# Second attention: the second pair's probability-value product behind the second scores and the values' projection

### Which function is being tuned?

```python
q = (text_hidden @ Wq).reshape(B, T_text, N_HEADS, HEAD_DIM).transpose(0, 2, 1, 3)
k = (vision_tokens @ Wk).reshape(B, T_vis, N_KV_HEADS, HEAD_DIM).transpose(0, 2, 1, 3)
v = (vision_tokens @ Wv).reshape(B, T_vis, N_KV_HEADS, HEAD_DIM).transpose(0, 2, 1, 3)
k = jnp.repeat(k, GROUPS, axis=1)
v = jnp.repeat(v, GROUPS, axis=1)
scores = jnp.einsum('bhtd,bhsd->bhts', q, k) / scale
scores = jnp.where(mask, scores, -jnp.inf)
attn = jax.nn.softmax(scores, axis=-1)
out = jnp.einsum('bhts,bhsd->bhtd', attn, v)
out = out.transpose(0, 2, 1, 3).reshape(B, T_text, N_HEADS * HEAD_DIM)
return out @ Wo
```

### What does the change do?

In the pass of the second attention, three of the engines' lists are put in another order; no instruction is added or dropped. TensorE does the second head's scores and the values' projection (`A(3)`) ahead of the second pair's product. ScalarE does the second exponential and the values' high half ahead of the second pair's high half. VectorE does the second reciprocal, the values' low half, the second pair's low half and head 0's low half ahead of the biases of heads 2 and 3.

```diff
@@ pe_body
                 A(2)
                 score(0)
+                score(1)
+                A(3)
                 if B_:
                     pe_values(pe, i, 1)
-                score(1)
-                A(3)
                 score(2)
                 score(3)
@@ act_body
                     act_exp(act, a, 0, parA)
+                    act_exp(act, a, 1, parA)
+                    act_v(act, a, 0)
                 if B_:
                     act_attention(act, i, 1)
-                if A:
-                    act_exp(act, a, 1, parA)
-                    act_v(act, a, 0)
                 for n in range(3):
                     piece(n)
@@ dve_body
                     dve_recip(dve, a, 0)
                 prepare(1)
+                if A:
+                    dve_recip(dve, a, 1)
+                prepare(2)
+                if A:
+                    dve_v(dve, a, 0)
+                prepare(3)
                 if B_:
                     dve_attention(dve, i, 1)
-                prepare(2)
-                if A:
+                if A:
+                    dve_low(dve, a, 0)
+                    prepare(4)
                     dve_bias(dve, a, 2)
-                    prepare(3)
+                    prepare(5)
                     dve_bias(dve, a, 3)
-                    prepare(4)
-                    dve_recip(dve, a, 1)
-                    dve_low(dve, a, 0)
-                    prepare(5)
-                    dve_v(dve, a, 0)
                     prepare(6)
                     piece(0)
                     dve_recip(dve, a, 2)
```

### Where does the old version spend its time?

How to read it: one execution, slowest core, us unless ns; L and a number is a source line. 1 busy time by engine, 2 the same in 40 slices (tenths; PEclk the granted TensorE clock), 3 DMA queues, 4 the chain that set the end, 5 groups by cost and what they waited for, 6 DMA issues and landing times. The chain is left out here.

```text
span 2167.4 us, 36704 instructions
## 1 busy us (share of the span) xinstructions
PE 1992.7 (92%) x11876; PEld 1160.7 (54%) x11876; DVE 1527.0 (70%) x3525; ACT 1134.3 (52%) x2340; POOL 764.9 (35%) x1396
## 2 busy tenths in 40 slices
PE   2899999999999946999589999999998998999999
PEld 1455555555555522444466666666775554444444
DVE  7688788888877867999878687687666896221221
ACT  4566656666666765777635445444443686111211
POOL 1465555656565614565133333333333000000000
PEclk8899999999999968999799999999999999999999
DMA  4433543534453352000043434332433640000000
GB/s 179 99 83 88 112 74 74 122 84 84 103 113 73 78 185 93 0 0 0 24 95 63 106 59 105 58 61 55 85 59 59 152 110 27 11 10 20 5 15 19
DMA packets 368321, 153.97 MB, mean 71 GB/s; under 512 B 341984, under 2 KB 344032, under 8 KB 366624
## 3 DMA queue, kind: packets, MB, share of 16 engines
q1 hardware_dynamic: 368016, 151.99, 31.0%
q10 hardware_dynamic: 144, 0.00, 0.0%
HBM read 63.84 MB, written 4.21 MB: 31 GB/s over the span
## 5 line engine op out<-in xcount | busy, mean ns | idle before, releaser
L764 ACT ACTIVATE l0x_probs<-l0x_score,l0x_bias,l0x_gain_q 128x256 f32<-128x256 f32 x256 | 142.0, 564 | 159.7 <-DVE l0x_bias L899 159.2
L764 ACT ACTIVATE l1x_probs<-l1x_masked,l1x_bias 128x256 f32<-128x256 f32 x256 | 127.7, 499 | 147.2 <-DVE l1x_halves L933 89.0
L75 PE MATMUL l1x_proj<-l_xT,l1x_W 128*128 128x256 f16 x1536 | 180.3, 275 | 2.9 <-DVEq L1187 2.9
L75 PE MATMUL l0x_proj<-l_w,all_cT 128*128 128x512 f16 x768 | 178.9, 384 | 2.8 <-DVEq L1187 2.8
L1098 POOL TENSOR_SCALAR l1x_recip_up<-l1x_recip,l1x_mask_now 128x2 f32<-128x2 f32 x128 | 48.9, 382 | 375.1 <-DVE l1x_recip L914 259.2
L75 PE MATMUL l0x_out<-l_w,l0x_oT 128*128 128x512 f16 x768 | 176.7, 380 | 0.0
L75 PE MATMUL l1x_out<-l1x_W,l1x_oT 128*128 128x512 f16 x768 | 171.9, 381 | 0.0
L75 PE MATMUL l0x_proj<-l_w,l_xT 128*128 128x512 f16 x768 | 171.0, 379 | 0.0
L75 PEld LDWEIGHTS l1x_proj<-l_xT,l1x_W 128*128 128x128 f16 x1536 | 151.0, 98 | 35.2 <-issue 3.7
L933 DVE SCALAR_TENSOR_TENSOR l0x_halves<-l0x_probs,l0x_recip_up,l0x_halves 128x256 f16<-128x256 f32 x256 | 112.2, 480 | 48.3 <-POOL l0x_halves L1102 47.3
L1122 POOL TENSOR_TENSOR l0x_root<-l0x_variance,all_minus_half 128x4 f32<-128x4 f32 x128 | 140.7, 1099 | 10.7
(11 more groups left out here) (263 smaller groups left out, 4420.0 us busy)
## 6 DMA issues: line engine op xcount, KB each, us to landing
mid_stage<-in_gu_idxT SPq DMA_DIRECT2D x32, 344.0 KB, 4.9
mid_stage<-in_wq SPq DMA_DIRECT2D x8, 1024.0 KB, 5.9
mid_stage<-in_wo SPq DMA_DIRECT2D x8, 1024.0 KB, 9.3
mid_stage<-in_down_idxT SPq DMA_DIRECT2D x34, 128.0 KB, 2.7
all_x<-in_x SPq DMA_DIRECT2D x4, 1024.0 KB, 15.0
l_xT<-in_out_wT SPq DMA_DIRECT2D x4, 1024.0 KB, 13.7
out_x<-all_x SPq DMA_DIRECT2D x16, 256.0 KB, 2.0
mid_stage<-in_gate_wT SPq DMA_DIRECT2D x3, 1024.0 KB, 5.4
```

The lines of the kernel that those rows point to most:

```text
L75: mm = pe.matmul(out, lhs(a, k), rhs(b, k), start=first and n == 0, stop=last and n == len(passes) - 1)
L764: ins = nc.scalar.activation(probs[:, h % 2, qt, :], src, ACT.Exp, bias=bias[:, h, qt:qt + 1], scale=gain_q[:, qt, h:h + 1] if rms else -1 ...
```

### How long did it take before?

| | |
|---|---|
| median of 3 runs | 2169.24 us (2166.88 to 2169.95) |
| the profiled execution, its own time | 2168.7 us |
| the profiled execution, its span | 2167.4 us |
| second attention in the span | about 1081 to 1682 us |
| TensorE matmul busy | 1992.7 us, 92% |
| VectorE busy | 1527.0 us, 70% |
| ScalarE busy | 1134.3 us, 52% |
| GpSimd busy | 764.9 us, 35% |

### Did it help?

About level: a run takes 0.23% less time than it did.

| | before | whole change |
|---|---|---|
| median, 10 runs each | 2169.34 us (2166.6 to 2172.7) | 2164.86 us (2161.66 to 2168.04) |
| ratio to before, 95% interval | | 0.9977 (0.9970 to 0.9985) |
| the same again, in another job | 2169.52 us (19 runs) | 2166.53 us (12 runs), 0.9987 (0.9979 to 0.9996) |
| span of the profiled execution | 2167.4 us | 2163.6 us |

A forecast was written before the change was run, and what follows sets the result against it. It took TensorE to bound the kernel where the change acts. Waits gone -4.9, scores held up +0.5 and the last batch's later end +0.7 made -3.7 us, so 2165.5 us, range 2159 to 2174.

The forecast's parts named there:

- The main cause: Second attention: second pair's product waits for the last transposed probabilities; moved behind about 2 us of TensorE work, gaining 4.9 us.
- The softmax's delay: VectorE's new order: third exponential and head 1's low half 0.5 to 0.7 us later; margin 1.57 us shrinks to about 0.9.
- The two terms of the passes: Second attention's passes: 4.9 us gained from waits, about 0.5 us lost at first scores where weights are split.
- the first term: Second pair's product in the second attention: about 4.9 of TensorE's 5.39 us idle time would go.
- the four stretches: Four 50 us stretches of the second attention, where TensorE's idle time was 1.27 + 2.22 + 0.71 + 1.19 = 5.39 us.
- mostly hold: First pair's product: margin after head 1's flip, shrinking from 1.57 to about 0.9 us, would mostly suffice.
- The last batch: Last batch of the second attention, with nothing to hide behind: its chain ends about 0.7 us later.
- The way to the other side: Weights looked at or split: first pair's product waits 0.6 us in some 20 batches, about 2176 us; slower by over 0.2%: 0.20.

The follow-up runs named there:

- the second trace: The whole change against the kernel before, run again on the chip of the run without the flip wait: 2166.53 us, 3.0 us under before.

### Why was the prediction right, and which of its steps missed?

**The main cause held.** It said that the second pair's product waits for the transposed probabilities of heads 2 and 3, and that standing about 2 us later on TensorE it would no longer. Before there were eleven such waits ahead of the last pass, of 0.62, 0.58, 0.21, 0.48, 0.89, 0.35, 0.52, 0.71, 0.70, 0.19 and 0.30 us; with the change none is left there. The old order with that wait alone taken out (the second pair's product read the first pair's probabilities, which had long landed) took 2162.54 us against 2169.52. TensorE's move alone, with VectorE and ScalarE in their old order, also left none, and won 3.43 of the 5.05 us in the 30 passes; by its time, 2167.49 us against 2169.50, the gain is just not clear of noise. The order of VectorE and ScalarE without TensorE's move took 2183.27 us, with more of these waits than before. So the kernel is 4.5 us faster (3.0 us in a second job) because these waits are gone, and less so than it could be because the new order brought others.

**The softmax's delay held.** It said that head 1's low half would come 0.5 to 0.7 us later and that the margin of its flip would shrink from 1.57 us to about 0.9. Measured in a pass without waits: 0.62 us later, and a margin of 0.97 us (0.46 us later in passes in which VectorE doesn't look at weights).

**The two terms of the passes were both mis-sized; that they offset each other was luck.** It took 4.9 us off for the waits and put 0.5 us back for scores held up where weights are split, 4.4 us net. The old order without the wait shows the first term: 30 passes in 549.54 us instead of 557.80, 8.26 us. The 4.9 us are the idle times of ten of the eleven waits. The one of 0.62 us lay outside the four stretches that were added up, and two more waits, 0.25 us at a first pair's product and 0.21 us at scores, went with the rest. And an idle time is not all that a wait costs:

```profile
1153.86 0.82 PE L75 MATMUL l1x_score<-l1x_kT,l1x_qT 128*128 128x256 f16 x6
1155.26 1.46 PE L75 MATMUL l1x_out<-l1x_probsT,l1x_v 128*128 128x512 f16 x6 [0.58 <-DMA l1x_probsT<-l1x_halves]
```

The product begins 1.40 us after the scores, and where nothing waits 0.66 us after them (1246.97 to 1247.63 in the trace of before): 0.74 us late, and that pass is 18.99 us long (1149.95 to 1168.94), 0.74 over the 18.25 us of a pass without waits. The bracket counts from the end of the scores' row, which a row without a wait overlaps by 0.16 us. 4.93 + 0.62 + 0.46 us and 13 times 0.16 are 8.1 of the 8.26 us.

Against that the passes with the change took 552.75 us, so 3.2 us came back instead of 0.5 (3.7 in the second trace); net 5.05 us (4.56). By where TensorE began late, about 1.0 us of the 3.2 came at the scores, twice what was forecast; 1.0 us at first pairs' products, which it had let "mostly hold"; and 1.1 us in the middle of two output projections, which its sum had not at all. It gave "faster by over 0.2%" a chance of 0.37 and "within 0.2%" 0.43; the first measurement, 0.23%, lies in the one and the second, 0.13%, in the other.

**A step that was missing: the passes that prepare the next group's scales.** The 1.1 us in the output projections are there; with the first pairs' products behind them these passes hold some 1.4 us of what came back. The prediction did not count VectorE's preparation steps, the first of which waits for a transfer and stands ahead of the second pair's low half, before as after. The timeline of such a pass with the change, whose first pair's product began at 1277.85:

```profile
1286.58 0.58 ACT L792 ACTIVATE l1x_oT<-l1x_out 128x512 f16<-128x512 f32 x1
1287.02 2.32 PE L75 MATMUL l1x_out<-l1x_W,l1x_oT 128*128 128x512 f16 x10
1287.05 1.07 DVE L444 TENSOR_REDUCE l1x_top<-l1x_all_tops 128x4 f32<-128x512 f32 x1 [2.15 <-DMA l1x_all_tops<-tops]
...
1288.46 0.68 DVE L956 SCALAR_TENSOR_TENSOR l1x_v<-l1x_proj,l1x_v 128x512 f16<-128x512 f32 x1
...
1289.12 0.68 DVE L940 SCALAR_TENSOR_TENSOR l1x_oT<-l1x_out,l1x_oT 128x512 f16<-128x512 f32 x1
...
1289.86 3.19 PE L75 MATMUL l1x_out<-l1x_W,l1x_oT 128*128 128x512 f16 x14 [0.52 <-DVE l1x_oT L940]
...
1295.51 1.47 PE L75 MATMUL l1x_proj<-all_cT,l1x_W 128*128 128x256 f16 x12
1297.08 1.46 PE L75 MATMUL l1x_out<-l1x_probsT,l1x_v 128*128 128x512 f16 x6
```

VectorE sits idle for 2.15 us until the maxima land, 0.65 us before, when the second scores and with them head 1's bias, which stands ahead of that step, came later. The step begins 1287.05 - 1277.85 = 9.20 us after the pass's first product, before 8.41 us (1287.97 - 1279.56): the last of VectorE's reductions that feed the transfer began 1.63 us after that product instead of 1.08. And behind the step the second reciprocal and the values' low half now come first: the pair's low half begins 11.27 us after the first product, before 9.60 (1289.16 - 1279.56). Its high half was ready from 1286.58 + 0.58 = 1287.16 on, and TensorE, in the middle of the output projection, waits for it. The Trainium skill's page "PSUM — Partial Sum Buffer", section "Engine vs sequencer instructions", calls VectorE's queue a strict FIFO; the rows agree, since the pair's low half, whose input stood at 1287.16, began only at 1289.12, behind that step and what follows it. This pass took 1297.08 - 1277.85 = 19.23 us, 0.98 over a bare one: 0.68 us by this wait, and 0.26 us because the next first pair's product came 1.57 us after the projection at 1295.51, where 1.31 is usual. The passes of the kind were 0.67, 0.98 and 0.13 us over, before 0.00, 0.37 and 0.00 (0.00, 0.42 and 0.00 in the old order without the wait). The rest, about 1.8 us, came in the passes that split weights and those behind them (0.08, 0.36, 0.61, 0.63 and 0.09 us over), where the first pair's product or the next scores came late.

**The last batch cost 0.46 us of the 0.7 forecast; behind it TensorE's clock makes a difference of its own.** The two products of the last pass, before and with the change:

```profile
1667.15 1.46 PE L75 MATMUL l1x_out<-l1x_probsT,l1x_v 128*128 128x512 f16 x6 [2.15 <-DMA l1x_probsT<-l1x_halves]
1672.58 2.27 PE L75 MATMUL l1x_out<-l1x_probsT,l1x_v 128*128 128x512 f16 x6 [3.97 <-DMA l1x_probsT<-l1x_halves]
```

```profile
1662.38 2.51 PE L75 MATMUL l1x_out<-l1x_probsT,l1x_v 128*128 128x512 f16 x6 [2.62 <-DMA l1x_probsT<-l1x_halves]
1667.82 2.72 PE L75 MATMUL l1x_out<-l1x_probsT,l1x_v 128*128 128x512 f16 x6 [2.92 <-DMA l1x_probsT<-l1x_halves]
```

From the output projection ahead of the last pass to its first product the kernel before took 1667.15 - 1659.65 = 7.50 us and the old order without the wait 7.51; the changed kernel took 1662.38 - 1654.42 = 7.96 us and in its second trace 7.97. To the second product it was 5.42 to 5.44 us in all four. From there to the next stage's first matmul they took 11.33 us (before), 12.17 (old order without the wait), 12.13 and 11.50 (the change), and that is clock: the second product and the last output projection together were 8.53, 9.37, 9.33 and 8.69 us long, and what is left is 2.80 or 2.81 us in each. The granted clock from the output projection ahead to that first matmul was 0.92, 0.79, 0.79 and 0.86, a mix of its two levels, 2.4 and 1.2 GHz. Since the old order without the wait, whose work there is as before, has the slower clock too, the change is not shown to cause this. In the first trace the 5.05 us won in the passes, less 0.46 and 0.80 us here, are the 3.8 us by which the span fell. The Trainium skill's page "TensorE: Matmul & The Clock Gate", Part 1, says that TensorE's clock is halved after idling; the traces agree in kind, since these products come slow only in the first and the last pass, where TensorE idles 2 to 6 us before them. With only TensorE's list changed the first of those products stayed at 1.46 us behind an idle time of 2.74 us, and in the old order without the wait it took 2.42 us behind 2.16 us, so the length of the wait by itself doesn't decide it.

**The way to the other side came at about a tenth of its size.** It was that the first pair's product would wait some 0.6 us in about 20 passes, 12 us. With the change that product came late in five of the 30 passes, by 0.12 to 0.52 us, 1.4 us in all; before it did in two, 0.6 us in all. Only one of the five has a bracket, 0.36 us, as idle times under some 0.15 us and the overlap of 0.16 us stand in none.

### What carries over to other kernels?

Where one engine is busy nearly all the time, moving a waiting step behind work that is ready wins just what the wait delayed; a pass that did not wait wins nothing, so count the waits first, and take only those out to learn the ceiling (here 7.0 us by the medians, of which the reordering won 3.0 to 4.5). When other engines' lists are reordered to match, look for a step in them that itself waits for a transfer: everything behind it inherits that wait, as the pair's low half did here. And test such matching orders without the move that they serve: alone they cost 13.8 us.

### What did the runs show of the hardware?

A wait of TensorE delays it by 0.16 us more than the idle time in the bracket: passes with one wait were longer by the idle time and 0.16 us (0.58 us idle, 0.74 us longer; 0.21 us idle, 0.37 us longer). Two products that follow without a wait overlap by that much in the timeline (a row of 1.47 us from 1302.31 us, the next from 1303.62 us). In the middle of the output projection it is the same: the eleventh matmul began 1289.86 - 1287.02 = 2.84 us after the first, where ten take 2.16 us in a row without a wait (24 in 5.18 us), so 0.52 us of idle delayed it by 0.68 us.

In the last pass the granted clock differed between executions whose work there is the same: 0.92 before and 0.79 in the old order without the wait, from the output projection ahead of the pass to the next stage, and that stretch differed by 0.84 us (24.26 and 25.10 us), more than several of the terms that the prediction argued about.
